# Two token tiles in one transfer of 4 KB rows, even tokens as tile 0 and odd ones as tile 1

**Profiler page.** How to read it: one execution, slowest core, us unless ns; L and a number is a source line. 1 busy time by engine, 2 the same in 40 slices (tenths; PEclk the granted TensorE clock), 3 DMA queues, 4 the chain that set the end, 5 groups by cost and what they waited for, 6 DMA issues and landing times.

```text
span 73.1 us, 1157 instructions; the slowest of 8 cores (71.5 to 73.1 us)
## 1 busy us (share of the span) xinstructions
PE 67.9 (93%) x415; PEld 58.2 (80%) x415; DVE 55.6 (76%) x105; ACT 36.1 (49%) x68; POOL 7.6 (10%) x17
## 2 busy tenths in 40 slices
PE   4995599999999999999999999999999999999950
PEld 1323389999898999899999989898888888888940
DVE  1078479787786999999979769699899996378730
ACT  6201495847719797967649195817324702004000
POOL 4024001900000000000000000000000001803600
PEclk9999999999999999999999999999999999999999
DMA  0869999999999999999999972000000000000052
GB/s 0 212 159 250 316 285 291 314 327 305 289 364 313 339 346 317 279 334 341 349 305 316 243 175 76 1 0 0 0 0 9 0 0 0 0 0 0 0 215 72
DMA packets 5189, 13.05 MB, mean 179 GB/s; under 512 B 576, under 2 KB 832, under 8 KB 5056
## 3 DMA queue, kind: packets, MB, share of 16 engines
q1 hardware_dynamic: 5184, 12.98, 57.6%
HBM read 12.46 MB, written 0.52 MB: 178 GB/s over the span
## 4 chain that ended last, share of the span: by engine, by line
PE 84%; DMA 9%; SPq 1%; DVE 1%; ACT 1%; issue 0%
PE sum_bank L435 32%; PE gu_bank L457 31%; DMA gu_raw<-first 9%; PE gu_bank L595 8%; PE gu_bank L542 7%; PE gu_bank L476 3%; PE sum_bank L476 2%; SPq L266 1%; PE turn_bank L442 1%; DVE out_sb L825 1%; PE turn_bank L520 1%; ACT gu_w L324 1%; PE gu_bank L442 0%; PE turn_bank L512 0%
## 5 line engine op out<-in xcount | busy, mean ns | idle before, releaser
L457 PE MATMUL gu_bank<-xT_hi,gu_w 128*128 128x256 f32 x128 | 18.7, 280 | 0.0
L457 PEld LDWEIGHTS gu_bank<-xT_hi,gu_w 128*128 128x128 f32 x128 | 16.9, 188 | 0.4
L435 PE MATMUL sum_bank<-down_w,hT 128*128 128x512 f32 x60 | 15.4, 392 | 0.0
L435 PEld LDWEIGHTS sum_bank<-down_w,hT 128*128 128x128 f32 x60 | 10.8, 188 | 1.9
L677 DVE TENSOR_TENSOR gu_w<-gu_raw,gu_w 128x1024 fp32r<-128x1024 f32 (+1 forms) x9 | 10.7, 1191 | 1.8 <-ACT gu_w L337 1.8
L435 PE MATMUL sum_bank<-fuse_w,rT 128*128 128x512 f32 x42 | 10.4, 395 | 0.0
L457 PE MATMUL gu_bank<-xT_lo,gu_w 128*128 128x256 f32 x64 | 10.0, 279 | 0.0
L337 ACT ACTIVATE gu_w<-gu_raw 128x1024 fp32r<-128x1024 f32 (+1 forms) x9 | 9.2, 1024 | 0.0
L435 PEld LDWEIGHTS sum_bank<-fuse_w,rT 128*128 128x128 f32 x42 | 7.7, 188 | 1.5
L457 PEld LDWEIGHTS gu_bank<-xT_lo,gu_w 128*128 128x128 f32 x64 | 8.6, 188 | 0.0
L316 ACT ACTIVATE xT_hi<-turn_bank 128x256 fp32r<-128x256 f32 (+1 forms) x4 | 2.0, 488 | 12.9 <-PE turn_bank L442 12.9
(11 more groups left out here) (78 smaller groups left out, 89.0 us busy)
## 6 DMA issues: line engine op xcount, KB each, us to landing
gu_raw<-pairs SPq DMA_DIRECT2D x9, 512.0 KB, 11.4
third_raw<-thirds SPq DMA_DIRECT2D x11, 256.0 KB, 11.2
gu_raw<-first SPq DMA_DIRECT2D x4, 256.0 KB, 7.1
q_val<-q_w SPq DMA_DIRECT2D x1, 1024.0 KB, 11.0
gu_raw<-tail SPq DMA_DIRECT2D x2, 448.0 KB, 12.7
gu_raw<-branch SPq DMA_DIRECT2D x1, 515.5 KB, 9.0
X<-x SPq DMA_DIRECT2D x2, 256.0 KB, 3.5
q_zero<-q_zeros SPq DMA_DIRECT2D x1, 256.0 KB, 11.8
```

Source lines behind the costliest of these rows:

```text
L435: mm = pe.matmul(ps, a, b, start=(first and j == 0), stop=(last and j == len(pairs) - 1))
L457: mm = pe.matmul(gu_bank[s % GU_BANKS][:, half * T:(half + 1) * T], gu_w[:, s % GU_SLOTS, part, col:col + P], xT[:, k, :], start=(first an ...
```

**Old kernel.**

| | before |
|---|---|
| median of 3 runs | 74.39 us |
| the profiled execution's own time | 74.89 us |
| its span, slowest core (core 2) | 73.1 us |
| spans of the 8 cores | 71.5 to 73.1 us |
| TensorE busy | 67.9 us (93%) |
| VectorE busy | 55.6 us (76%) |
| ScalarE busy | 36.1 us (49%) |
| transfers | 13.05 MB, mean 179 GB/s |

**Reference program.**

```python
def layernorm(x):                       # over the last axis, 512 wide, eps 1e-5
    return (x - mean(x)) / sqrt(var(x) + eps)

h = layernorm(x)                        # x: 2048 tokens x 512
up   = h @ up_w.T                       # 512 -> 128
d    = h @ gate_w.T - local_point       # 512 -> 128
out  = up @ local_approx_output.T
for m in 1..6:                          # powers of d, the last two masked by |d| <= 2.5
    out += (d**m * exp(-discount[m]) * up) @ fuse_weight[:, :, m-1].T
ffn  = silu(h @ ffn_gate_w.T) * (h @ ffn_up_w.T) @ ffn_down_w.T     # 512 -> 1248 -> 512
x    = x + out + ffn
x    = x + layernorm(x) @ dequantised(qweight, scales, zeros).T + bias
```

**Patch.** The two transfers of the tokens become one: partition p receives rows 2p and 2p+1 of `x` as one piece of 4 KB, so that tile 0 holds the even tokens and tile 1 the odd ones. VectorE waits once, for the whole transfer, and TensorE's first fillers wait for it too. The stores write a tile into every second row of `out`. Nothing else is changed; the issue of the first weights follows one transfer sooner.

```diff
-        x_loaded = [sem(f"x_loaded{i}") for i in range(TILES)]
+        x_loaded = sem("x_loaded")
...
-            for i in range(TILES):
-                sp.dma_start(X[:, i, :], x[i * P:(i + 1) * P, :]).then_inc(x_loaded[i], 16)
+            sp.dma_start(X[:, :, :], x.rearrange("(p i) h -> p i h", i=TILES)).then_inc(x_loaded, 16)
             for i in range(2):
                 sp.dma_start(gu_raw[:, i, 0:H], first[2 * i, :, :]).then_inc(half_loaded[i], 16)
                 sp.dma_start(gu_raw[:, i, H:GUW], first[2 * i + 1, :, :]).then_inc(gu_loaded[i], 16)
...
             for n, (i, c, w) in enumerate(OUT_PARTS):
                 sp.wait_ge(out_ready, n + 1)
-                sp.dma_start(out[i * P:(i + 1) * P, c:c + w], out_sb[:, i, c:c + w]).then_inc(stored, 16)
+                sp.dma_start(out.rearrange("(p i) h -> p i h", i=TILES)[:, i, c:c + w], out_sb[:, i, c:c + w]) \
+                    .then_inc(stored, 16)
...
             def first_turns():
-                pe.wait_ge(x_loaded[0], 16)
+                pe.wait_ge(x_loaded, 16)
                 warm_up(WARM_STATS)
...
+            dve.wait_ge(x_loaded, 16)
             for i in range(TILES):
-                dve.wait_ge(x_loaded[i], 16)
                 stats(i, i)
```

**Forecast.** TensorE, busy nearly without a break from about 9 us, bounds the kernel, so the first real product's start decides: 0 to 0.4 us later in the slowest core. Sum 74.39 + 0.2 = 74.6 us, range 74.0 to 75.4 us.

**Outcome.** New time over old: 1.032, so slower.

| | before | after |
|---|---|---|
| median | 74.39 us (3 runs), 75.28 us (6 runs) | 76.66 us (6 runs, 76.13 to 76.83) |
| ratio after to before, 95% interval | | 1.032 [1.027, 1.037] |
| the profiled execution's own time | 74.89 us | 76.65 us |
| span of its slowest core | 73.1 us (core 2) | 74.9 us (core 7) |
| spans of the 8 cores | 71.5 to 73.1 us | 72.3 to 74.9 us |

The kernel is 3.2% slower, some 2.3 us (76.66 less 74.39 us). (The ratio compares fast runs alone; of the 6 of the kernel before it leaves out 76.16, 81.45 and 81.58 us, which lift its median.)

What follows compares the result with a forecast made beforehand.

Steps and rivals of the forecast that it cites:

- The head start of tile 0: Kernel start, VectorE: two statistics in a row take 2.2 us, so the first normalisation starts at 6.9 to 7.3 us.
- 1.0 us of slack: Slowest core's start: rounding of the turned tile ends at 7.47 us, weights can be rounded at 8.45 us.
- the sum: Whole kernel: first products 0 to 0.4 us later in the slowest core, 74.39 + 0.2 = 74.6 us.
- Where the tokens land: Token load at the start: the single transfer lands near the old second one, an estimated 4.7 to 5.1 us.
- the weights that leave 0.43 us sooner: First weights' load: one issue fewer, bytes ahead unchanged, landing at 8.0 to 8.4 us; weights gain 0.4 us.
- The clock: TensorE idle between 3.9 and 5 us: granted clock falls, costing about 1.7 us, 76.1 us; slower by over 2% 0.10.
- The prediction's own 9.0 to 9.4 us: Slowest core: turns of the second tile, ahead of the first real product, end at about 9.0 to 9.4 us.
- cores whose weights came early: Start of other cores: they lose more, core 1 from 7.87 to near 9.1 us; a part returns through later weights.
- Nothing for the stores: Stores into every second row of the output: they write the same bytes, so no time was given to them.

**Why the prediction was wrong.**

It forecast 74.6 us and no change beyond 2%; measured were 76.66 us, 3.2% slower. The main cause is that every core now starts from the landing of all its tokens, without the head start of the first tile, and that this landing is later than assumed: 5.88 us in the slowest core instead of 4.7 to 5.1 us. With nothing but a common wait for both tiles added to the kernel before, it took 75.81 us (ratio 1.020); the rest of the loss is the later landing. With enough fillers to hold the clock the parts can be told apart:

- **The head start of tile 0, about 0.9 us (1.2%).** With the common wait and four more fillers in the kernel before, it took 75.01 us, ratio 1.012. The prediction had this mechanism: two statistics in a row, 1.1 us each, would use up 1.0 us of slack. Measured, the second one starts 1.02 us after the first. The price was wrong, 0.2 us in the sum; the paragraph behind this list says why.
- **Where the tokens land, about 1.0 us (1.4%, the changed kernel with the same fillers, 1.026, against 1.012).** This is the step that failed most: "the single transfer should land near the old second one, an estimated 4.7 to 5.1 us". The average over the cores was right, 5.06 us; the slowest core's 5.88 us and the largest, 6.00 us, were not. The time is that of the slowest core, and the estimate had no spread. The prediction also took the weights that leave 0.43 us sooner (measured, 0.47 us) as a pure gain. They are a cost: with nothing changed but their issue, put back from 1.16 us to 1.56 us, the kernel took 75.71 us instead of 76.66 us (1.017 [1.008, 1.026] against 1.032 [1.027, 1.037]), and the latest tokens came at 5.16 us. What they gain is nothing, as no core waits for them any more.
- **The clock, 0.4 to 0.6 us (0.6% by the ratios, 1.032 against 1.026).** The prediction named it as the strongest way to a slower kernel. After an idle stretch from 4.21 to 5.99 us and short bursts of fillers TensorE was granted 0.50 of its clock from 8 to 11 us in the slowest core, and the way from tokens to first product took 4.74 us instead of 3.88 us. With four more fillers (products that only keep TensorE busy) the kernel took 76.04 us. The price of 1.7 us named for it was too high. By the Trainium skill, TensorE: Matmul & The Clock Gate, section "What's actually happening", the throttled state is the default one and activity releases it. The rows agree in that the granted clock fell only behind the idle stretch, and that with more fillers in the wait no core had a mean clock below 0.99, nor a first pair of turns longer than 0.44 us.

The sum itself had a step that failed: it took a delay worked out from one execution and added it to the time of another. In all eight kernels profiled, the execution's time is the start of the slowest core's first product plus 65.8 to 66.0 us. The execution read for the prediction had that start at 9.01 us and took 74.89 us; the median of 74.39 us stands for a start near 8.4 us (an estimate, 74.39 less 66.0). The prediction's own 9.0 to 9.4 us thus meant 75.0 to 75.4 us (an estimate by the same sum), not 74.6 us. The slack was that execution's, too: only in 3 of its 8 cores does the timeline show ScalarE waiting before its first rounding of weights (0.97 us in the slowest, 0.69 and 0.32 us). In the other five the tokens set the start, so that a lost head start counts in full. ScalarE in core 2 and in core 4 of the kernel before:

```profile
8.45 0.72 ACT L324 ACTIVATE gu_w<-gu_raw 128x256 fp32r<-128x256 f32 x2 [0.97 <-DMA gu_raw<-first]
...
7.81 0.71 ACT L324 ACTIVATE gu_w<-gu_raw 128x256 fp32r<-128x256 f32 x2
```

From the 9.2 us in the middle of the forecast to the measured 10.62 us it is 1.0 us of landing (5.88 against 4.9 us) and 0.4 us of way from tokens to first product (4.74 against 4.3 us); with the 0.5 us between 74.89 and 74.39 us these are 1.9 of the 2.1 us by which the forecast missed.

Smaller points. That way was taken as 4.3 us (9.0 to 9.4 less 4.7 to 5.1 us) and is 3.9 us at full clock. Of the cores whose weights came early, core 1 was to start at 9.1 us and get a part of the loss back: it started its first product 2.4 us later (7.87, now 10.24 us), and its span grew by 2.0 us (72.4, now 74.4 us), so 0.4 us came back; cores 5 and 7 got nothing back (starts 2.61 and 2.05 us later, spans 2.9 and 2.2 us longer). Nothing for the stores was right within 1%: with two transfers again, and the odd and even tokens and their stores kept, the kernel took 74.69 us (1.006 [1.001, 1.010]).

How the weights delay tokens issued ahead of them is shown only so far. In four of the eight cores of the changed kernel no byte moved before 2.1 us, and the late tokens are those of these four (5.27 to 6.00 us; the others by 4.84 us). So late a start was seen in half of the cores, 20 of 40, with the new forms of the token transfer (one transfer, or two that take every second row), and in 1 core of 24 with the old form; why is open. In such cores the tokens came by 5.16 us with the weights issued at 1.56 us. In the slowest core of the changed kernel 151 GB/s over the first 5.0 us are 0.76 MB moved, more than the 0.52 MB of tokens, while the tokens were not complete until 5.86 us. Weights were thus moved ahead of the last token bytes; the kernel before does this as well (127 GB/s, 0.64 MB by 5.0 us, second tile there at 5.1 us), so it is not by itself what is new. The Trainium skill, DMA: Bandwidth & Descriptors, section "Why a DMA increments its semaphore by 16 and not by 1", says that a transfer runs on up to 16 engines that finish independently and that only the full count means that all has landed; the bytes above agree with some engines being done with tokens while another is not. Which engine was last, and why, no run here tells.

**What to carry to other kernels.**

Before merging two loads, look at who consumes the first one while the second is on its way: here 0.47 us gained for the weights behind them cost a head start worth 0.9 us (1.2%), and the weights that left sooner were themselves a loss. The Trainium skill has both sides in Perfetto Trace Analysis, section "DMA Optimizations": larger transfers use the memory better, and splitting may let the work start sooner; at this start of a kernel the merged load gained nothing, and the split one had the head start. When the time is that of the slowest of eight cores, a landing time must be estimated for the latest core and with the traffic behind it, and an issue that comes sooner is a gain only where a wait for it is seen in the chain; elsewhere it may slow what is ahead of it. A delay worked out in one execution belongs on that execution's own time, not on a median that lies 0.5 us lower. And a longer wait at the start needs more fillers with it: here four more took back 0.4 to 0.6 us that the clock had cost.

**What was not expected of the hardware.**

- A transfer's landing depends on the one issued behind it: 512 KB of tokens came at 4.3 to 5.2 us with weights following at 1.56 us, and at 4.2 to 6.0 us with weights at 1.16 us. The soonest core is the same, the spread doubles. It is not the only cause: with two transfers and the weights at 1.62 us, one core of one execution had its tokens at 6.48 us.
- The first bytes of a transfer issued at 0.73 us moved after 2.1 us in 20 of 40 cores, in the five kernels whose token transfer is one of 512 KB or takes every second row, and before it in 23 of the 24 cores of the three kernels with two plain transfers.
- TensorE ran slow in cores where the records show a full clock. In core 1 of the changed kernel the two first turns took 0.69 us, as in the slow stretch of core 7, against 0.44 us in core 6, and the five fillers of 512 columns before them 2.32 us in one piece, while the granted clock reads 1.00 throughout; two such fillers together took 0.59 us in core 7 before its clock fell. The durations tell it; the mean clock of a core does not. The seven fillers at the very start took 3.17 us, 0.45 us each, also with a clock that reads 1.00.
- 256 rows of 2 KB took 0.43 us to issue and 128 rows of 4 KB 0.37 us: the row count hardly matters for the issue.
